# A four-layer graph network kernel: stage ends without a GpSimd drain, run positions and loads moved, and tile-end rows for the carry table read during attention

**Profile.** How to read it: one execution, slowest core, us unless ns; L and a number is a source line. 1 busy time by engine, 2 the same in 40 slices (tenths; PEclk the granted TensorE clock), 3 DMA queues, 4 the chain that set the end, 5 groups by cost and what they waited for, 6 DMA issues and landing times. The chain is left out here.

```text
span 4724.6 us, 79487 instructions
## 1 busy us (share of the span) xinstructions
PE 2978.8 (63%) x16421; PEld 2270.8 (48%) x16421; DVE 3249.1 (69%) x8136; ACT 1617.1 (34%) x4109; POOL 3297.4 (70%) x3443
## 2 busy tenths in 40 slices
PE   3355555555356665555758888888856666666666
PEld 2255555555233333333457778778743334334333
DVE  8666666666355555555857777777665888888885
ACT  8311111111145554444413333333222444444442
POOL 5677777777677777774367777777544777777773
PEclk9999999999965555555579999998856898888996
DMA  2233333333366666664178888888522666666662
GB/s 57 44 80 78 78 79 78 78 78 78 88 208 211 215 216 212 211 213 141 55 261 288 282 277 276 276 280 282 181 58 85 182 183 181 184 182 184 181 185 66
DMA packets 666451, 775.94 MB, mean 164 GB/s; under 512 B 259392, under 2 KB 529587, under 8 KB 666388
## 3 DMA queue, kind: packets, MB, share of 16 engines
q1 hardware_dynamic: 404340, 454.83, 31.9%
q0 software_dynamic: 111360, 133.32, 12.5%
q10 hardware_dynamic: 150688, 187.09, 11.0%
HBM read 428.34 MB, written 346.54 MB: 164 GB/s over the span
## 5 line engine op out<-in xcount | busy, mean ns | idle before, releaser
L655 POOL DMA_INDIRECT rec_s<-r_rec,r_place_i x808 | 778.5, 964 | 256.2 <-issue 234.5
L2055 POOL DMA_INDIRECT e_bg<-b_tab,e_idx x808 | 770.0, 953 | 257.7 <-issue 219.4
L1843 POOL DMA_INDIRECT e_feats<-n_tab,e_idx x808 | 762.3, 944 | 246.3 <-issue 239.3
L1587 POOL DMA_INDIRECT e_x<-in_x,e_idx x707 | 681.1, 963 | 237.6 <-issue 214.5
L617 PE MATMUL r_got<-r_seen,r_hot_t 128*128 128x25 f32 x1616 | 379.5, 388 | 417.8 <-issue 293.0
L617 PEld LDWEIGHTS r_got<-r_seen,r_hot_t 128*128 128x128 f32 x1616 | 359.7, 328 | 433.9 <-issue 301.8
L559 DVE SCALAR_TENSOR_TENSOR r_junk<-r_row,key,consts 128x128 bf16<-128x128 int32 x808 | 237.4, 349 | 311.1 <-DMA r_row<-in_src_flat 311.1
L2095 PE MATMUL e_z<-e_h,e_w 128*128 128x512 f32 x404 | 268.7, 752 | 204.7 <-ACT e_h L2115 204.7
L1906 PE MATMUL e_qp<-e_qg,e_same 128*128 128x194 f32 x1616 | 301.6, 341 | 139.4 <-DVE e_prod L1983 96.0
L636 ACT CAST r_hot_t<-r_flip 128x512 f32<-128x512 bf16 x202 | 118.2, 585 | 784.2 <-PE r_flip L602 784.2
L1916 PE MATMUL e_sump<-e_weighted,e_same 128*128 128x194 f32 x1616 | 365.0, 383 | 2.7 <-ACT e_rows L1955 0.2
(11 more groups left out here) (372 smaller groups left out, 7051.1 us busy)
## 6 DMA issues: line engine op xcount, KB each, us to landing
run<-e_rows ACTq DMA_DIRECT2D x404, 256.0 KB
run<-e_rows ACTq DMA_DIRECT2D x101, 784.0 KB
q_rows<-e_zero SPq DMA_DIRECT2D x101, 776.0 KB
e_qg<-q_rows SPq DMA_DIRECT2D x101, 776.0 KB
r_row<-in_src_flat SPq DMA_DIRECT2D x202, 256.0 KB
a_rows<-e_zero SPq DMA_DIRECT2D x101, 512.0 KB
e_ag<-a_rows SPq DMA_DIRECT2D x202, 256.0 KB, 3.7
e_dst<-dst_keys SPq DMA_DIRECT2D x101, 256.0 KB
```

What stands on the lines that cost most here:

```text
L655: pool.indirect_dma_start(rec_s, bass.IndirectOffsetOnAxis(place_i[:, ch.s, t:t + 1], 0), rec[:, ch.s, t, :], None).then_inc(sent[ch.s], 16)
L1587: pool.indirect_dma_start(sent_x[:, un.s, q, h, :], None, a["x"], bass.IndirectOffsetOnAxis(idx[:, un.s, h, q:q + 1], 0)).then_inc(got[un. ...
L1843: pool.indirect_dma_start(feats[:, un.s, t, 0:D], None, n_tab, bass.IndirectOffsetOnAxis(idx[:, un.at(four), t:t + 1], 0)).then_inc(got[un ...
L2055: pool.indirect_dma_start(b_g[:, ch.s, t, :], None, b_tab, bass.IndirectOffsetOnAxis(idx[:, ch.s, t:t + 1], 0)).then_inc(got[ch.s], 16)
```

**Timings so far.**

- median of three executions: 4719.95 us (4718.05 to 4720.04)
- the profiled execution: own time, span in the profile: 4726.4 us, 4724.6 us
- busy share PE, DVE, ACT, GpSimd (POOL): 63%, 69%, 34%, 70%
- histogram: 21.3 to 157.7 us
- sort: 174.8 to 1241.1 us (first mark to GpSimd's last issue)
- edges of layers 0 and 1: 1263.5 to 2198.2 us
- attention, edges: 2372.1 to 3413.8 us
- gathers beside the carry table: 3418.9 to 3450.2 us, 25 of them
- edges of layer 3: 3613.3 to 4646.7 us
- GpSimd busy of 100 us in the edge stages: 75.6 to 75.9 us
- TensorE busy of 100 us and granted clock: layers 0 and 1; attention; attention from 3300 to 3400 us; layer 3: 60 at 0.55; 88 at 0.92; 89 at 0.84; 63 at 0.91

**Reference program.**

```python
# layer 0
edge_feat = mish(x[src] + edge_attr_16 @ We + b)
aggr = segment_sum(edge_feat, dst)
# layer 1, by source
seg_sum, seg_max, cnt = segment_sum(edge_attr_32, src), segment_max(edge_attr_32, src), counts(src)
h = relu(concat([seg_sum, seg_max, seg_sum / cnt, u]) @ W1 + b1) @ W2 + b2
# layer 2: attention of two heads
e = edge_attr_32 @ We
alpha = sum(q[dst] * (k[src] + e)) / 8
ex = exp(alpha - segment_max(alpha, dst)[dst])
agg = segment_sum(ex / segment_sum(ex, dst)[dst] * (v[src] + e), dst)
# layer 3, by source
m = silu(silu(concat([x[src], x[dst], weight]) @ eW1 + eb1) @ eW2 + eb2)
agg = segment_sum(m, src)
# after every layer
x = layernorm(x + layer(x))
```

**Change tried.** The blocks and `end_stage` no longer drain GpSimd. `starts(0)` and `starts(1)` become `starts_on` and run inside the sort's block, at the head and at the tail of VectorE's work. The opening waits for three loads in place of seven; the target keys are unpacked in the sort's block. The small loads and zeroed tiles of the edge stages move to the opening. In attention the last rows of tiles 0 to 767 and the target keys of all tiles are read while the stage runs; `carry_over` reads the remaining 40 rows only. The core of the diff:

```diff
-            nc.all_engine_barrier()
+            nc.all_engine_barrier(sem_only=True)
             nc.clear_and_free_semaphores(taken_sems)
             taken_sems.clear()
-            nc.all_engine_barrier()
+            nc.all_engine_barrier(sem_only=True)
...
+        src_c, first_i = sb("src_c", [P, TILES], I32), sb("first_i", [P, 7], I32)
+        w3d, w3m, w3c = sb("w3d", [P, P]), sb("w3m", [P, P]), sb("w3c", [P, 2])
+        we, be = sb("w0we", [32, P]), sb("w0be", [P, 1])
+        tails = sb("tails", [P, 7, RW])
...
+        weight_views += [
+            (we[0:16, 0:D], a["L0_We_kernel"]), (we[16:32, D:P], a["L0_We_kernel"]),
+            (be[0:D, :], as_column(a["L0_We_bias"])), (be[D:P, :], as_column(a["L0_We_bias"])),
+            (src_c[:, :], a["src_cols"]), (first_i[:, :], a["dst_first"]),
+            (w3d[:, :], a["L3_eW1"][2 * D:2 * D + 1, :].rearrange("a b -> (a b)").partition_broadcast(P)),
...
-            loaded, split, made = sem("k_loaded"), sem("k_split"), sem("k_made")
-            with nc.Block() as block:
+            loaded, split, inited, rest = sem("k_loaded"), sem("k_split"), sem("k_inited"), sem("k_rest")
+            made, blank = sem("k_made"), sem("k_blank")
+            with nc.Block(no_gpsimd_drain=True) as block:
...
-                    sp.dma_start(keys_i[:, 1, :], a["dst_cols"]).then_inc(loaded, 16)
                     sp.dma_start(src_i[:, :], a["src_rows"]).then_inc(loaded, 16)
+                    sp.wait_ge(blank, 4)
+                    sp.dma_start(keep_f.rearrange("(p f) o -> p (f o)", p=P), keep1_f[:, :]).then_inc(inited, 16)
+                    sp.dma_start(keys_i[:, 1, :], a["dst_cols"]).then_inc(rest, 16)
                     for k in range(2):
-                        sp.dma_start(near[:, k, :], a["dst_after"][1 - k:EP + 1 - k].rearrange("(p f) -> p f", p=P)).then_inc(loaded, 16)
-                    sp.dma_start(x[:, :, :], a["x"].rearrange("(b p) f -> p b f", p=P)).then_inc(loaded, 16)
+                        sp.dma_start(near[:, k, :], a["dst_after"][1 - k:EP + 1 - k].rearrange("(p f) -> p f", p=P)).then_inc(rest, 16)
+                    sp.dma_start(x[:, :, :], a["x"].rearrange("(b p) f -> p b f", p=P)).then_inc(rest, 16)
                     sp.dma_start(next_i[:, :], a["dst_next"]).then_inc(next_in, 16)
...
+                    dve.memset(keep1_f[:, :], 1.0).then_inc(blank, 1)
+                    dve.memset(zero_f[:, :], 0.0).then_inc(blank, 1)
+                    dve.memset(q_zero[:, :], 0.0).then_inc(blank, 1)
+                    dve.memset(we[:, :], 0.0).then_inc(blank, 1)
...
-                    dve.wait_ge(loaded, 112)
-                    for k in range(2):
-                        dve.tensor_scalar(half_i[:, k, 0, :], keys_i[:, k, :], P - 1, None,
-                                          ALU.bitwise_and).then_inc(split, 1)
-                        dve.tensor_scalar(half_i[:, k, 1, :], keys_i[:, k, :], 7, None,
-                                          ALU.logical_shift_right).then_inc(split, 1)
+                    dve.wait_ge(loaded, 48)
+                    dve.tensor_scalar(half_i[:, 0, 0, :], keys_i[:, 0, :], P - 1, None, ALU.bitwise_and).then_inc(split, 1)
+                    dve.tensor_scalar(half_i[:, 0, 1, :], keys_i[:, 0, :], 7, None, ALU.logical_shift_right).then_inc(split, 1)
...
-                    dve.tensor_copy(key[:, :], keys_i[:, 0, :])
-                    dve.wait_ge(split, 4)
-                    for k in range(2):
-                        dve.tensor_copy(lane[k][:, :], half_i[:, k, 0, :])
-                        last = dve.tensor_copy(blk[k][:, :], half_i[:, k, 1, :])
-                    dve.tensor_scalar(minus_lane[:, :], half_i[:, 0, 0, :], -1.0, None, ALU.mult)
-                    last = dve.tensor_tensor(keep_d[:, :], near[:, 0, :], near[:, 1, :], ALU.is_equal)
-                    last.then_inc(made, 1)
+                    dve.wait_ge(split, 2)
+                    dve.tensor_copy(lane[0][:, :], half_i[:, 0, 0, :])
+                    dve.tensor_copy(blk[0][:, :], half_i[:, 0, 1, :])
+                    dve.tensor_scalar(minus_lane[:, :], half_i[:, 0, 0, :], -1.0, None, ALU.mult).then_inc(made, 1)
                     dve.wait_ge(made, 1)
+            return inited, rest
...
+        MARKS_AT = 10
+        def starts_on(dve, k, sums, w, copied, prefixed, chain):
+            links = [0]
+            def link(ins):
+                links[0] += 1
+                ins.then_inc(chain, 1)
+                dve.wait_ge(chain, links[0])
+            dve.tensor_copy(count[k][:, :], sums).then_inc(copied, 1)
+            dve.wait_ge(copied, 1)
...
+        def totals_on(pe, k, copied, prefixed):
+            pe.wait_ge(copied, 1)
+            pe.matmul(totals[:, 0, 0:BLOCKS], upper, count[k][:, :], start=True, stop=True)
+            pe.matmul(totals[:, 1, 0:BLOCKS], ones, count[k][:, :], start=True, stop=True).then_inc(prefixed, 1)
...
-                with nc.Block() as block:
+                with nc.Block(no_gpsimd_drain=True) as block:
...
-                        sp.wait_ge(keep1_made, 1)
-                        sp.dma_start(keep_f.rearrange("(p f) o -> p (f o)", p=P), keep1_f[:, :]).then_inc(inited, 16)
-                        sp.dma_start(keep["d"].rearrange("(p f) -> p f", p=P), keep_d[:, :]).then_inc(written, 16)
-                        sp.wait_ge(keyed, 2)
-                        sp.dma_start(dst_keys.rearrange("(p f) -> p f", p=P), dst_key[:, :]).then_inc(written, 16)
...
                         pipeline(sp, [(fetch, 0)])
+                        sp.wait_ge(hopped, 1)
+                        sp.dma_start(keep["d"].rearrange("(p f) -> p f", p=P), keep_d[:, :]).then_inc(written, 16)
+                        sp.wait_ge(keyed, 2)
+                        sp.dma_start(dst_keys.rearrange("(p f) -> p f", p=P), dst_key[:, :]).then_inc(written, 16)
                         sp.wait_ge(marked, 16 * BLOCKS)
...
                     def _(dve):
-                        dve.memset(zero_f[:, :], 0.0)
-                        dve.memset(keep1_f[:, :], 1.0).then_inc(keep1_made, 1)
+                        starts_on(dve, 0, src_sums, w[:, 0], copied[0], prefixed[0], chain[0])
+                        dve.tensor_copy(key[:, :], keys_i[:, 0, :])
                         dve.tensor_copy(seen[:, RING - 1, TPC - 1], start[0][:, :]).then_inc(seeded, 1)
+                        dve.wait_ge(rest, 64)
+                        dve.tensor_scalar(half_i[:, 1, 0, :], keys_i[:, 1, :], P - 1, None, ALU.bitwise_and).then_inc(unpacked, 1)
+                        dve.tensor_scalar(half_i[:, 1, 1, :], keys_i[:, 1, :], 7, None, ALU.logical_shift_right).then_inc(unpacked, 1)
...
+                        dve.tensor_tensor(keep_d[:, :], near[:, 0, :], near[:, 1, :], ALU.is_equal).then_inc(hopped, 1)
+                        dve.wait_ge(unpacked, 2)
+                        dve.tensor_copy(lane[1][:, :], half_i[:, 1, 0, :]).then_inc(unpacked, 1)
+                        dve.tensor_copy(blk[1][:, :], half_i[:, 1, 1, :]).then_inc(unpacked, 1)
+                        dve.wait_ge(unpacked, 4)
...
+                        dve.wait_ge(final, 1)
+                        starts_on(dve, 1, dst_sums, w[:, 1], copied[1], prefixed[1], chain[1])
...
+                        totals_on(pe, 0, copied[0], prefixed[0])
                         pe.wait_ge(seeded, 1)
...
-                        pe.wait_ge(final, 1)
+                        totals_on(pe, 1, copied[1], prefixed[1])
...
+                            if ch.first:
+                                act.wait_ge(rest, 64)
...
                         pool.wait_ge(inited, 16)
+                        pool.wait_ge(chain[0], MARKS_AT)
...
-        def column(name, ap, ctx):
-            t = sb(name, [ap.shape[0], 1], F32, ctx)
...
+                with nc.Block(no_gpsimd_drain=True) as block:
...
-                        for b in range(7):
-                            n = sizes[b]
-                            sp.dma_start(tails[0:n, b, :], last[b * (P // PER):b * (P // PER) + n // PER]).then_inc(tails_in, 16)
+                        n = sizes[6]
+                        sp.dma_start(tails[0:n, 6, :], last[6 * (P // PER):6 * (P // PER) + n // PER]).then_inc(tails_in, 16)
                         sp.wait_ge(kept, 2)
...
                         sp.wait_ge(stored, 16)
...
                     def _(pe):
-                        pe.wait_ge(tails_in, 16 * 7)
                         for j in range(2):
                             for b in range(7):
+                                if (j, b) == (0, 6):
+                                    pe.wait_ge(tails_in, 16)
                                 n, bank_, lo = sizes[b], b // 4, (b % 4) * P
...
-                        dve.wait_ge(dst_in, 16)
-                        link(dve.tensor_tensor(cont[:, :], dst_t[:, 1:TILES + 1], dst_t[:, 0:TILES], ALU.is_equal))
-                        link(dve.tensor_scalar(fresh[:, :], cont[:, :], BIG, -BIG, ALU.mult, ALU.add))
...
```

(137 more changed lines are left out.)

17 lines of the change are left out of this document (3 added, 14 removed).

**Predicted.** GpSimd's indirect transfers, or TensorE in attention, were taken to pace the stages, with gains only from idle time at handovers: 8 + 12 + 16 + 10 + 7 + 19 + 1 = 73 us, so 4647 us, range 4632 to 4670.

**Effect.** Faster: a run takes 1.3% less time than it did.

The changed kernel takes 4657.93 us (median of four, 4656.09 to 4658.68), the kernel before 4719.69 us (4718.05 to 4720.04): 61.8 us less, ratio 0.9869 with a 95% interval of 0.9852 to 0.9886. The forecast was 4647 us, range 4632 to 4670. Its profiled execution took 4658.68 us, its span is 4656.9 us. That is 67.7 us under the span of before, in part because the profiled execution of before was itself 6.7 us over its median.

The account below looks back on a forecast made before the run.

Parts of the forecast that it names:

- Opening: Start to histogram: VectorE waits for three loads, part of its work moved behind; histogram 8 us earlier, limited by SyncE's load queue.
- Histogram to sort: Handover with 18.86 us GpSimd idle: 6 us must stay, 12 us go, reaching the end because GpSimd paces the sort.
- Sort to edges: Handover into the first edge stage, 22.46 us idle: 6 us stay, 16 us go.
- into attention: Handover into the attention stage: 14.47 us idle shrink to 4.5, a gain of 10 us.
- into layer 3: Handover into the last edge stage: 11.78 us idle shrink to 5, a gain of 7 us.
- the doubtful one: At the handovers: if part of the idle is landing and not a drain, terms shrink by about 2 us each.
- Carry table: TensorE starts 19 us sooner with six of seven row blocks there; 25 gathers beside it become the bound: 19 us.
- The change touches none of those loops.: Inside stages: loops paced by GpSimd's indirect transfers, or TensorE in attention, are untouched, so only idle at handovers is priced.
- The remaining handovers: All handovers not priced separately: together a gain of 1 us.
- The strongest way to the other side: Attention, 1030 us: clock falling from near 0.92 to 0.84 would add about 87 us, making the time 4734 us.

**Why the forecast of 4647 us came out 11 us too low.**

The kernel took 4657.93 us, 61.8 us less than the 4719.69 us before, and lay in the range of 4632 to 4670 us. The main cause of the gain is that idle time at the handovers between stages went: by the profiled spans the opening, four handovers and the wait of the carry table gave 73.4 us together, and one stage that became 9.4 us longer took part of it back. Two parts were told apart: taking the drains out of the kernel before (GpSimd's at the end of every block, those of all engines in the two meetings between stages), with nothing moved, saved 21.8 us; moving the work with the drains left in saved 34.7 us; both together about 62 us.

**Opening, 8 us expected.** Right: the first gather of the histogram came 8.8 us earlier.

**Histogram to sort, 12 us, kept to the end because GpSimd paces the sort.** Right: 12.2 us. With the drains out alone this stretch shrank by 5.9 us; the rest is the merged block.

**Sort to edges 16 us, into attention 10 us, into layer 3 7 us.** Right, each forecast a little low: 17.3, 10.8 and 9.0 us were gained, the last over the whole nodes stage before it. The drains' own part, by the kernel with the drains out alone, was 6.5, 6.4 and 4.1 us. That part was the doubtful one, as the same gap could have been landing time, which has to be waited for.

**Carry table: GpSimd's 25 gathers, ending 31.3 us after they begin, become the bound, 19 us.** The mechanism was right and the term too large: 15.3 us. With the tile-end rows put back the stretch from the first gather beside the table to the first gather from it took 51.3 us, as before, against 35.9 us. The 25 gathers became the bound, but took 35.6 us from the first one's start to the last one's end in place of 31.3 us. Three of them lasted 2.36 to 2.43 us in place of 0.95. The timeline of the changed kernel around one that was not held and two of the three:

```profile
3387.09 1.05 DVE L1201 TENSOR_TENSOR c_drop<-c_top 97x807 f32<-97x807 f32 x1
3387.11 0.95 POOL L734 DMA_INDIRECT n_agg<-run,end_p  x1 [0.30 <-issue]
...
3390.95 1.84 DVE L1209 TENSOR_TENSOR_SCAN c_total<-c_drop,c_part 97x808 f32<-97x808 f32 x1
3391.13 2.41 POOL L734 DMA_INDIRECT n_agg<-run,end_p  x1 [0.30 <-issue]
...
3407.56 1.82 DVE L1253 TENSOR_TENSOR n_xb<-x,w2bp 128x1600 f32<-128x1600 f32 x1
3407.84 2.36 POOL L734 DMA_INDIRECT n_agg<-run,end_p  x1 [0.31 <-issue]
```

The two long gathers were issued 0.2 and 0.3 us after VectorE had begun an operation of 1.8 us with both inputs in SBUF, and end 0.8 us after that operation does. The one at 3387.11 us, issued 0.02 us after such an operation had begun, took 0.95 us. In the kernel before, the scans ran when the gathers were over (3454.3 us against 3450.2 us), and `n_xb` fell on a gather of the next block:

```profile
3470.92 1.83 DVE L1259 TENSOR_TENSOR n_xb<-x,w2bp 128x1600 f32<-128x1600 f32 x1
3471.30 2.26 POOL L733 DMA_INDIRECT n_past<-carry,carry_i  x1 [0.30 <-issue]
```

The Trainium skill, "SBUF — State Buffer", section "Who interferes with whom", states that a VectorE instruction with two SBUF inputs contends with a GpSimd instruction that reads SBUF, and that the order of issue decides which of the two is blocked. The long gathers agree, each issued after VectorE's operation and held until it was over; the one issued 0.02 us behind was not held.

Of the 4.3 us that the 25 gathers took more, some 1.3 us come back in the next stretch, since `n_xb` no longer falls on a gather there: from the first gather from the table to layer 3 the changed kernel takes 134.2 us, and 135.5 us with the tile-end rows put back, where `n_xb` meets such a gather again (2.27 us). These 1.3 us are part of the 9.0 us above.

**"The change touches none of those loops."** This step failed, and it is the largest miss. The first edge stage took 948.0 us in place of 938.6, 9.4 us given back. Its loop is the same but for the zero tile that it clears `q_rows` from; its tiles lie elsewhere in SBUF, since tiles moved to the opening now lie ahead of them. With 32 unused bytes per partition ahead of them the changed kernel's stage took 938.2 us and the whole kernel 4651.87 us (4649.94 to 4653.73; on that chip the kernel before took 4724.79 us). With 22496 unused bytes in the kernel before, which puts the stage's index tile and all tiles of its loop behind it at the changed kernel's addresses, the stage took 948.7 us and the kernel 4737.06 us. In eight traces, one of each kernel, there is no exception:

| index tile at byte | stage of layers 0 and 1, us | kernels |
|---|---|---|
| 80352 | 938.6, 938.4 | before; drains out alone |
| 103392 | 938.6 | changed, stage's preparation put back |
| 102880 | 938.2 | changed, 32 bytes on |
| 102848 | 948.0, 948.2, 948.3, 948.7 | changed; moves alone; tile-end rows put back; before, shifted |

The fast starts are all 224 over a multiple of 256 (32 over one of 64), the slow one is 192 over (0). The time is not lost evenly: for some 450 us both placings do the same work (721 and 720 matmuls in 400 us), then TensorE does 365 in 200 us with the one and 350 with the other. Which tile of the stage matters, why it shows only from there on, whether a transfer's or an engine's access is slower, and which residues are good were not tried, so the mechanism stays open. What is shown is that placing alone makes the difference.

**The remaining handovers, 1 us.** They gave nothing. From the last store issue of an edge stage to the next stage's first gather it is 3.9, 5.1 and 3.9 us before and 3.9, 5.3 and 3.8 us after. The 2.2 us more between attention's last gather and the carry table lie ahead of that last store issue, in attention's last tiles, and they are not shown to be the change's: that stretch takes 30.6 us in the trace of the kernel before and 32.4 to 33.6 us in the seven others, 32.8 us in the kernel before with its tiles shifted and no instruction changed.

**The strongest way to the other side, attention at a lower clock, 4734 us.** It did not happen: attention's gathers took 1016.2 us from first to last in both kernels, and four stretches of 100 us of attention in the changed kernel had a granted clock of 0.90 to 0.94.

**The sum.** By the profiled spans 8.8 + 12.2 + 17.3 + 10.8 + 9.0 + 15.3 - 9.4 - 2.2 = 61.8 us, where 73 us were expected; the timed medians differ by 61.8 us too, an agreement to a tenth that is chance, as neither the 2.2 us nor the sort's 5.3 us, left out here, are shown to be the change's. The forecast's errors partly cancelled: 9.4 us for the placing, 3.7 for the carry table, 1 for the remaining handovers and the 2.2 us on one side, 5.1 us by which the other five terms were low on the other.

**What to carry to other kernels.**

Price a handover as what must stay (landing, a meeting, the first index), and expect a gain from leaving the drains out where GpSimd has issued indirect transfers and ends last: it was worth 4 to 6.5 us at each such place here and nothing beside a longer chain. When waits are moved so that another engine becomes the bound, look at what will now run beside that engine: 25 gathers took 4 us more once two scans and an addition of VectorE ran with them. After any change of the tiles that live long, compare the untouched stages too: one of 940 us moved by 1% through its addresses alone, and a pad of 32 bytes took it back.

**What the runs showed of the hardware that was not expected.**

- GpSimd's drain at the histogram's end held the other engines up by 6.3 us (7.91 and 7.90 us of idle with it, 1.59 and 1.51 without), although the last gather had landed and was being copied at 157.5 us, and the next block began at 164.5 us.
- Without the drain the meeting at a block's end does not wait for GpSimd's work: in the changed kernel ScalarE and VectorE begin the block after the carry table at 3406.1 us, while GpSimd issues gathers of the block before it until 3410.5 us. The timeline of the changed kernel:

```profile
3406.05 1.28 ACT L1309 ACT_TABLE_LOAD   x1 [4.44 <-PEq L1135]
3406.10 0.25 DVE L1251 TENSOR_SCALAR n_wg<-w2m,w2g 64x64 f32<-64x64 f32 x1 [9.32 <-PEq L1135]
...
3410.51 0.95 POOL L734 DMA_INDIRECT n_agg<-run,end_p  x1 [0.30 <-issue]
3411.76 0.94 POOL L734 DMA_INDIRECT n_past<-carry,carry_i  x1 [0.30 <-issue]
```

- A stage with the same instructions took 938 or 948 us depending on where in SBUF its tiles lie, with 32 bytes deciding: 938.2 us with the pad, 948.0 us without. TensorE's matmuls in 700 us were 1248 and 1230.
